# A token-major residual made by whole and half transposes instead of fp32 matmuls with an identity

## The diff under test

The eight matmuls of one step used the residual as weights and a slice of the identity as the moving operand: for each block of 128 tokens one matmul made the first 64 features (unshifted) and one the last 64 (from the column one to the left, so shifted by one token). Now each block is first transposed whole, unshifted, with the full identity; after all four, the last 64 features of each block are overwritten by a transpose of the lower 64 partitions, read one column to the left, with the lower right quarter of the identity.

```diff
                         for i in range(NI):
                             o = i * P
-                            nc.tensor.matmul(ps[:, o:o + 64], xresT[:, b, 1 + o:1 + o + P], ident[:, 0:64],
-                                             start=True, stop=True)
-                            last = nc.tensor.matmul(ps[:, o + 64:o + P], xresT[:, b, o:o + P], ident[:, 64:P],
-                                                    start=True, stop=True)
+                            nc.tensor.transpose(ps[:, o:o + P], xresT[:, b, 1 + o:1 + o + P], ident[:])
+                        for i in range(NI):
+                            o = i * P
+                            last = nc.tensor.transpose(ps[:, o + 64:o + P], xresT[64:128, b, o:o + P],
+                                                       ident[64:128, 64:128])
                         last.then_inc(bank_filled, 1)
```

## The program it belongs to

```python
def shift_token(t):                       # second half of the features comes from the token before
    t1, t2 = jnp.split(t, 2, axis=-1)
    t2 = jnp.pad(t2, ((0, 0), (1, 0), (0, 0)))[:, :-1]
    return jnp.concatenate([t1, t2], axis=-1)

def _layer(x, wqkv, qs, ksc, wo, lg, lb, w1, b1, w2, b2):
    ...
    x = x + o @ wo
    h = shift_token(x)                    # <- this, token-major, is what the changed lines make
    mu = h.mean(-1, keepdims=True)
    var = h.var(-1, keepdims=True)
    h = (h - mu) / jnp.sqrt(var + 1e-05) * lg + lb
    h = h @ w1 + b1
    a, g = jnp.split(h, 2, axis=-1)
    h = a * jax.nn.gelu(g, approximate=False)
    x = x + h @ w2 + b2
    return x
```

## Baseline

| | |
|---|---|
| median of three runs | 775.93 us |
| the profiled execution | 776.96 us, span 774.9 us, mean granted TensorE clock 0.983 |
| TensorE matmuls busy | 711.0 us (92%), 5432 instructions |
| TensorE weight loads busy | 609.1 us (79%) |
| VectorE busy | 663.4 us (86%) |
| ScalarE busy | 563.9 us (73%) |
| GpSimd busy | 463.7 us (60%) |
| local steps, first and last start of the changed lines | 117.8 to 510.4 us |

### Profiler output for the unedited kernel

One profiled execution on the slowest core, in us unless ns is written; L12 is line 12 of the kernel. 1 busy time (PEld: TensorE's weight loads), 2 busy tenths in 40 slices (PEclk: granted clock), 3 DMA queues, 4 the chain that ended last, 5 costly groups with the idle time before them and its releaser, 6 DMA issues.

```text
span 774.9 us, 15768 instructions
## 1 busy us (share of the span) xinstructions
PE 711.0 (92%) x5432; PEld 609.1 (79%) x5432; DVE 663.4 (86%) x1564; ACT 563.9 (73%) x1589; POOL 463.7 (60%) x429
## 2 busy tenths in 40 slices
PE   4387899999899999897999899999999999999997
PEld 3276688877687777776778788899888989988886
DVE  6978989989899999989988958888798778887885
ACT  5567879878889788685787587657766666767664
POOL 6786655866677767786584735535554445444542
PEclk9779999999999999999999999999999999999999
DMA  7300000000110000211000000000000000000000
GB/s 215 89 22 2 22 2 22 22 1 22 28 26 1 22 21 22 55 59 32 1 22 2 1 22 1 1 2 14 1 2 0 1 16 1 1 2 14 1 2 14
DMA packets 14991, 15.61 MB, mean 20 GB/s; under 512 B 1728, under 2 KB 12736, under 8 KB 14912
## 3 DMA queue, kind: packets, MB, share of 16 engines
q1 hardware_dynamic: 14912, 14.61, 6.9%
HBM read 7.26 MB, written 1.05 MB: 11 GB/s over the span
## 4 chain that ended last, share of the span: by engine, by line
PE 63%; DVE 21%; POOL 7%; ACT 4%; issue 3%; SPq 1%; DMA 1%; DVEq 0%; POOLq 0%; ACTq 0%
PE bank L217 13%; PE bank L218 12%; PE bank L219 12%; PE bank L1114 8%; POOL rot L553 3%; PE bank L1221 3%; PE bank L1205 2%; DVE rot_b L951 2%; PE bank L1246 2%; DVE rot L944 2%; DVE sumsq L933 2%; POOL weights L559 2%; PE bank L1229 2%; DVE newton L967 2%; PE y_ps L217 1%
## 5 line engine op out<-in xcount | busy, mean ns | idle before, releaser
L565 POOL TENSOR_TENSOR weights<-weights,inv 128x512 f32<-128x512 f32 (+3 forms) x144 | 145.4, 1013 | 130.5 <-DVE inv L880 130.5
L676 ACT CAST WH<-bank 128x512 fp32r<-128x512 f32 (+3 forms) x144 | 82.2, 573 | 63.7 <-PE bank L1114 63.3
L545 POOL TENSOR_TENSOR rot<-rot,rot_b 128x512 f32<-128x512 f32 x64 | 83.8, 1309 | 62.1 <-DVE rot_b L951 62.0
L887 DVE TENSOR_TENSOR WL<-bank,WH 128x512 fp32r<-128x512 f32 (+3 forms) x144 | 95.2, 662 | 19.3 <-PE bank L219 9.9
L653 ACT ACTIVATE weights<-bank,negmax 128x512 f32<-128x512 f32 (+3 forms) x144 | 97.7, 679 | 17.5 <-DVE negmax L873 13.2
L873 DVE TENSOR_REDUCE negmax<-bank 128x1 f32<-128x512 f32 (+3 forms) x144 | 95.1, 660 | 15.3 <-PE bank L219 12.2
L660 ACT ACTIVATE weights<-bank,wnegmax 128x128 f32<-128x128 f32 x256 | 91.0, 375 | 18.0 <-DVE wnegmax L974 17.6
L1114 PE MATMUL bank<-ident,weights 128*128 128x128 f32 x552 | 84.7, 275 | 7.2 <-POOL weights L565 6.6
L1114 PEld LDWEIGHTS bank<-ident,weights 128*128 128x128 f32 x552 | 67.3, 141 | 22.6 <-issue 7.9
L553 POOL TENSOR_TENSOR rot<-rot,norm_inv 128x512 f32<-128x512 f32 x64 | 69.8, 1101 | 24.9 <-DVE norm_inv L968 24.9
L217 PE MATMUL bank<-WH,VH 128*128 128x256 f32 x280 | 83.1, 297 | 1.6 <-DVE gl L920 1.6
(11 more groups left out here) (177 smaller groups left out, 2151.3 us busy)
## 6 DMA issues: line engine op xcount, KB each, us to landing
V<-V SPq DMA_DIRECT2D x32, 192.0 KB, 3.0
V<-l_w_all_in SPq DMA_DIRECT2D x6, 259.5 KB, 3.5
gl<-l_w_all_in SPq DMA_DIRECT2D x6, 259.5 KB, 3.6
x_tok<-l_x_in SPq DMA_DIRECT2D x4, 256.0 KB, 5.8
out_dram<-x_tok SPq DMA_DIRECT2D x4, 256.0 KB, 2.3
KT<-l_rotary_in SPq DMA_DIRECT2D x1, 512.0 KB, 3.9
tables<-l_w_all_in SPq DMA_DIRECT2D x1, 512.0 KB, 3.4
tables<-l_w_all_in SPq DMA_DIRECT2D x1, 448.0 KB, 3.3
```

The source lines that it names most:

```text
L565: nc.gpsimd.tensor_tensor(w, w, inv[:, T % 8:T % 8 + 1].to_broadcast([P, n]), ALU.mult)\
L887: nc.vector.tensor_tensor(WL[:, half % 2, 0:n, q:q + P], ps[:, 0:n * P].rearrange("p (k q) -> p k q", q=P), f32(WH[:, half % 2, 0:n, q:q + ...
```

## Forecast, written ahead of the run

TensorE, closely followed by VectorE, was taken as the bound. Saving 0.83 us a step gave 6.6 us for eight; 63% is 4.2 us, raised to 4.6 us: 775.9 - 4.6 = 771.3 us, between 767.8 and 775.2 us.

## On the chip

Change in run time: -0.58%.

The changed kernel takes 771.61 us, median of five runs (771.28 to 773.78), beside 775.95 us of the kernel before in the same set (775.90 to 779.48): a ratio of 0.9942, 95% interval 0.9922 to 0.9962, or 3.0 to 6.1 us less. The profiled execution took 771.28 us, its span is 769.3 us.

The account below looks back on a forecast made before the run.

Parts of the forecast that it names:

- The main cause: In the eight local steps, single-pass transposes replace two-pass fp32 matmuls on TensorE: 0.88 us for 1.71 us a step.
- The cost of four half transposes: In each local step, four 64-partition transposes at 0.11 us each: 0.44 us, with half of that as lower bound.
- The changes between full and half array: Gaps on entering and leaving the half transposes in each local step: 0.55 us, counted only in the slower case.
- the sum: Per local step 0.88 us replaces 1.71 us, saving 0.83 us; 6.6 us for eight, of which 4.6 us reaches the end.
- the way to the other side: Half transposes in local steps don't overlap, 0.28 us each plus gaps: 2.1 us replaces 1.71 us, 778.5 us; slower 0.07.
- How much reaches the end: Of 6.6 us saved on TensorE over eight local steps, 4.6 us was claimed to shorten the kernel.
- an even share of about 0.7: Over all eight local steps, 4.6 us of TensorE's 6.6 us saving, starting from its 63% of the chain.
- a little more: Raised the saving from 4.2 us to 4.6 us, because the changed matmuls in the local steps' stretch waited least.
- these waits: Part of TensorE's saved time in the local steps turns into waits for VectorE, which holds 21% of the chain.

## Afterwards

### Why the prediction was right, and which of its steps were not

**The main cause, right.** The kernel became faster because TensorE sets the pace around the local steps and single-pass transposes took the place of fp32 matmuls there. The prediction held this. In the chain of waits of the last local step eight matmuls in 1.71 us became four whole transposes in 0.44 us and four half ones in 0.39 us. With the fp32 matmuls made twice the kernel took 14.1 us more for the 14.0 us added, and with the new transposes made twice, which hold TensorE slightly longer than the fp32 matmuls did, the gain was gone (1.6 us slower than before). The whole change took 771.61 us beside 775.95 us, ratio 0.9942 (0.9922 to 0.9962); 771.3 us had been forecast.

**The cost of four half transposes, right as a sum and wrong in its terms.** Each was taken at the 0.11 us of a whole one, because a pass of 64 columns had cost as much as one of 128: 0.44 us for four. They took 0.39 us, but not at 0.10 us each. The first ends 0.20 us behind the last whole transpose, and the other three follow at 0.06 to 0.07 us. So a half transpose among its like is well below 0.11 us, and entering the half array costs what this saves. That the sum came out near was luck. Whether the fewer rows or the fewer columns make it cheaper is not tested.

**The changes between full and half array, missed in the sum.** They stood only in the way to the other side, at 0.55 us a step. On entering they are in the 0.39 us; on leaving they cost 0.14 us on the matmul behind (0.43 us in place of 0.29 us), so that a step saves 0.74 to 0.78 us where 0.83 us was forecast.

**The way to the other side.** It had half transposes without overlap, 0.28 us each; they overlap, as above. Its own time doesn't follow from its terms either: 0.40 us more a step is 3.2 us for eight and 779.1 us, or 777.9 us with 63% of it, and not 778.5 us.

**How much reaches the end, wrong in its form.** The sum took an even share of about 0.7: TensorE's 63% of the whole chain, and "a little more" for which no row gave the size. There is no even share. Where TensorE's next input lies ready, all of it comes through (0.78 and 0.77 us at the second and third step), and where it doesn't, next to nothing does (0.12 and 0.01 us at the first and fourth; 0.03 us at the fifth in a profile without a clock drop). At the fourth step TensorE now waits 0.69 us for GpSimd's low part of the hidden layer, which before it reached just in time. With the change in the first, fourth and fifth step alone the time didn't move (ratio 0.9996, 0.9982 to 1.0010) and its profile gained 0.2 us; with it in the other five alone the stretch from the first step to the end was 0.12 us from that of the whole change (654.62 us beside 654.50 us). The seventh and eighth step gave 0.55 and 0.68 us, and 0.56 and 0.81 us in another profile. The prediction gave these waits to VectorE; that holds in part (0.27 us for VectorE's `rot_b` at the first step), but the 0.69 us at the fourth is for GpSimd.

**A loss that was not in the sum.** Between the fifth and the sixth step TensorE stands idle for 2.5 us, before and after alike. In the changed kernel the granted clock falls to half (1.2 GHz) in this pause and the nine matmuls behind it take 3.50 us in place of 2.17 us. It came in all three profiles of the changed kernel that have clock records and in neither of the two of the kernel before. So the gain from the first step to the end is 2.5 us, and would be 3.8 us without the drop (0.12 + 0.78 + 0.77 + 0.01 + 0.90 + 0.55 + 0.68). What tips the clock is open. The pause, and the 4.6 us of work ahead of it, are alike to 0.01 us in both kernels, and the last changed instructions lie more than 50 us ahead; with the new form in the fifth step but not in the second and third there was no drop. What the earlier steps do change is when the pause comes: it ends 246.20 us behind the start of the first step in the kernel before and 244.51 us in the changed one. With the new transposes made twice it ends at 246.98 us, and the clock fell 0.5 us after it, with TensorE at work. Whether the place of the pause in time decides was not tested.

**A part of the measured gain that is not explained.** The timed gain is 4.3 us, that from the first step to the end 2.5 us. As this stretch repeats within 0.1 us in each kernel's profiles, the remaining 1.8 us should lie ahead of the first step, where both kernels run the same instructions. There single executions differ: the first step starts between 114.80 and 119.19 us over ten profiles of seven kernels. The changed kernel started it at 114.80, 115.50 and 116.15 us, the one before at 117.91 and 117.94 us, but a kernel with the new whole transposes in all steps and no half ones at 119.19 us. The granted clock goes with part of this. In the first profile of the kernel before it was 0.59 between 25 and 50 us and 0.94 between 50 and 80 us, in that of the changed one 0.66 and 1.00. By these figures the one before stood at half clock for about 7 us longer (an estimate), which can cost up to 3.5 us; it started 3.11 us later. It isn't all: in the second profile of the kernel before the clock up to the first step was 0.93, as in the changed kernel's, and the start was 117.94 us. Whether the change shifts this start, or the samples do, is open. The forecast gain of 4.6 us was therefore met partly by luck: the measured one is a sum of 3.8 us of the kind forecast, less 1.3 us lost to the clock, and some 1.8 us that the forecast had no reason for.

### What to carry to other kernels

For each place where time leaves the bound engine, read what its next input waits for and how much earlier that could be taken: this caps the saving there, and the engine's share of the whole chain is no substitute. Adding time is not the mirror image of this: here all of what was added counted, and what was removed only in five of eight steps. An overlapping instruction's cost is read from the ends of its neighbours one by one: an average over four can hide a dear first one and three cheap ones. Where all orders are fixed, lay two traces side by side at the same instruction, so that a lead from before the first change, or a loss at one point, is seen at once.

### What the runs showed of the hardware

- A transpose of an fp32 tile of 128x128 costs 0.11 us in the chain, and an fp32 matmul with 64 moving columns 0.22 us in two passes of 0.11 us; so here the transpose is half as dear as a product with a slice of the identity, for twice the columns.
- A transpose of 64 partitions by 128 tokens costs 0.06 to 0.07 us behind another of its kind, and 0.20 us as the first behind whole ones; its load starts only after 0.17 us of idle time on the load engine.
- Going back from the lower 64 rows to the whole array costs TensorE 0.14 us where a matmul of 512 columns follows and 0.15 us where transposes follow.
- A clock drop can come with the program in a repeatable way without any difference in the pause that shows it: 2.5 us idle behind the same 4.6 us of work, no drop in four of four profiles of kernels without the new form in the second and third step, and a fall to half clock in six of six with it, in five of them in the pause and in one 0.5 us behind it.
